# L3's row sums from accumulators, square roots on ScalarE, and a reordered start of L1, in a four-layer kernel

**Trace summary.** How to read it: one execution, slowest core, us unless ns; L and a number is a source line. 1 busy time by engine, 2 the same in 40 slices (tenths; PEclk the granted TensorE clock), 3 DMA queues, 4 the chain that set the end, 5 groups by cost and what they waited for, 6 DMA issues and landing times.

```text
span 2414.7 us, 44438 instructions
## 1 busy us (share of the span) xinstructions
PE 2123.6 (88%) x15150; PEld 1778.8 (74%) x15150; DVE 1866.3 (77%) x3738; ACT 1322.9 (55%) x3140; POOL 1299.5 (54%) x1799
## 2 busy tenths in 40 slices
PE   5969999389999988999997899996899996759996
PEld 2348888278888877888886788885788884337775
DVE  5866665589999989999997677776778885857775
ACT  2213332488888877888884433332454554856662
POOL 4913333589999989999995211110444455721112
PEclk9979999699999999999998999998999998969998
DMA  3201110300000020000001300001000000010001
GB/s 130 83 35 70 70 70 1 126 14 17 14 19 16 19 84 17 18 15 21 14 6 43 86 26 20 27 14 59 8 8 8 8 4 1 1 53 23 21 20 36
DMA packets 38637, 80.07 MB, mean 33 GB/s; under 512 B 5904, under 2 KB 25680, under 8 KB 34480
## 3 DMA queue, kind: packets, MB, share of 16 engines
q1 hardware_dynamic: 38416, 77.24, 9.6%
HBM read 64.65 MB, written 12.58 MB: 32 GB/s over the span
## 4 chain that ended last, share of the span: by engine, by line
PE 58%; POOL 15%; DVE 14%; issue 7%; ACT 5%; DMA 0%; DVEq 0%; SPq 0%; POOLq 0%; ACTq 0%
PE bank L497 7%; PE bank L861 6%; PE bank L1352 4%; PE bank L320 4%; PE bank L877 3%; POOL l_tiny L1687 3%; PE bank L516 3%; PE bank L1367 3%; PE bank L1389 3%; PE bank L2485 3%; POOL l_cat L1738 3%; PE bank L1376 2%; PE bank L1859 2%; PE bank L2468 2%; PE bank L1358 2%
## 5 line engine op out<-in xcount | busy, mean ns | idle before, releaser
L1352 PE MATMUL bank<-l_wr,l_xq 128*128 128x256 f32 (+1 forms) x1024 | 214.7, 353 | 7.4 <-ACT l_raw L1461 7.4
L861 PE MATMUL bank<-m_xr,m_wgr 128*128 128x512 f32 x864 | 209.8, 391 | 1.5 <-DVE m_xr L980 1.5
L1687 POOL TENSOR_TENSOR l_tiny<-l_tiny,l_minus_half 128x6 f32<-128x6 f32 x128 | 175.4, 1370 | 10.7
L861 PEld LDWEIGHTS bank<-m_xr,m_wgr 128*128 128x128 f32 x864 | 157.6, 188 | 31.7 <-issue 2.0
L1352 PEld LDWEIGHTS bank<-l_wr,l_xq 128*128 128x128 f32 x1024 | 159.9, 193 | 25.3 <-issue 8.3
L1389 PE MATMUL bank<-l_wpr,l_cat 128*128 128x256 f32 x1024 | 166.7, 305 | 1.9 <-POOL l_cat L1738 1.9
L1475 ACT ACTIVATE xn_T<-bank,l_head_b,l_head_w 128x512 f32<-128x512 f32 x128 | 99.7, 779 | 117.6 <-PE bank L1400 117.6
L779 POOL TENSOR_TENSOR m_wgr<-m_wg,m_wgr 128x512 fp32r<-128x512 f32 x18 | 23.4, 1299 | 256.1 <-ACT m_wgr L768 255.0
L1619 DVE TENSOR_TENSOR l_raw<-l_raw,l_tiny 128x768 f32<-128x768 f32 x128 | 158.6, 1239 | 0.0
L1367 PE MATMUL bank<-xn_T 128*128 128x128 f32 x1024 | 141.0, 281 | 17.6 <-ACT xn_T L1447 16.0
L1738 POOL TENSOR_TENSOR l_cat<-l_yo,l_eo 128x512 fp32r<-128x512 bf16 x128 | 150.6, 1177 | 4.5 <-DVE l_yo L1563 3.1
(11 more groups left out here) (334 smaller groups left out, 6275.5 us busy)
## 6 DMA issues: line engine op xcount, KB each, us to landing
l_stage<-in_l_w SPq DMA_DIRECT2D x8, 1024.0 KB, 4.8
l_centred<-l_stage SPq DMA_DIRECT2D x6, 1024.0 KB, 4.1
l_stage<-l_centred SPq DMA_DIRECT2D x6, 1024.0 KB, 4.8
m_unsplit<-in_m_w SPq DMA_DIRECT2D x14, 384.0 KB, 3.3
m_wg<-in_m_gu SPq DMA_DIRECT2D x18, 256.0 KB, 2.7
x_norm<-in_ctxT_b SPq DMA_DIRECT2D x32, 128.0 KB, 2.0
l_stage<-in_l_wp SPq DMA_DIRECT2D x4, 1024.0 KB, 4.9
l_saved<-l_xs SPq DMA_DIRECT2D x16, 256.0 KB, 2.0
```

The costliest lines, as they stand in the source:

```text
L861: r = e.matmul(banks[2 * (n % 2) + half][:, :], WGR[:, u % 2, a, k, half, :], XR[:, b, k, cols], start=k == 0 and m == 0, stop=k == KT - 1 ...
L1352: r = e.matmul(to, XQ[:, q % 2, v, k, :], WR[:, j, part, k, h0 * P:h1 * P], start=k == 0 and part == 0, stop=k == KT - 1 and part == 1)
L1687: pool_own.did(e.tensor_tensor(r0, var, minus_half[:, :], ALU.pow))
```

**Old kernel.**

| What | us |
|---|---|
| median of three runs (lowest to highest) | 2413.65 (2410.63 to 2413.9) |
| the profiled execution's own time | 2416.46 |
| its span in the profile | 2414.7 |
| PE busy | 2123.6 (88%) |
| DVE busy | 1866.3 (77%) |
| ACT busy | 1322.9 (55%) |
| POOL busy | 1299.5 (54%) |

**Computes.**

```python
x = x + tanh(g_xattn[1]) * L1_xattn(layernorm(x), ctx, ...)    # norms its input once more
x = x + tanh(g_ffn[2])   * L2_ffn(layernorm(x), ...)           # rmsnorm of its input
x = x + tanh(g_xattn[3]) * L3_xattn(layernorm(x), ctx, ctx, gamma)

def L3_xattn(q, k, v, gamma):          # 8 heads
    qk = einsum('bhdq,bhdl->bhql', qh, kh) * scale
    sm = softmax(qk, axis=-1)
    return gamma * einsum('bhql,bhdl->bhdq', sm, vh).reshape(B, Dv, Lq)
```

**Modification.** In `layernorm` ACT's square root and DVE's reciprocal stand in for POOL's power, with a root taken of a constant ahead of the wait (not in L0). The weight splits that went on beside L1's double norm are reordered: the high parts of the first two weights between the roots, the first low part beside the second norm, the second behind the norming of batch 0; batch 1 is normed ahead of the loop. The splits of the first out weights go from steps 9 to 12 to steps 13 to 16, and two loads from steps 12 and 14 to 17 and 18. In L3 the exponent's accumulator gives the row sums; DVE inverts them and spreads them over 16 columns each, and PE turns that tile into PSUM, where `colm`'s product was. One group of turned probabilities goes from ACT to DVE, and PE makes the next step's first scores ahead of the third group.

```diff
     def newton_rstd(e, var, y, t2, eps, shifted, powered, beside=None):
             e.wait_ge(*powered)
+            dve_own.did(e.reciprocal(y, y))
+            e.wait_ge(*dve_own.all())
             dve_own.did(e.tensor_tensor(t2, y, y, ALU.mult))
...
-            def gpsimd(e):
+            def roots(e):
+                if load_root:
+                    e.activation(ln_t[:, 6, :], ones_row[:, :], ACT.Sqrt)
                 begin(e, ends)
                 e.wait_ge(*shifted(1))
-                e.tensor_tensor(rstd[:, :], var, neg_half[:, :], ALU.pow).then_inc(powered.sem, 1)
+                e.activation(rstd[:, :], var, ACT.Sqrt).then_inc(powered.sem, 1)
+                if between[0]:
+                    between[0](e)
                 if twice:
                     e.wait_ge(*shifted(2))
-                    e.tensor_tensor(y2, var2, neg_half[:, :], ALU.pow).then_inc(powered.sem, 1)
+                    e.activation(y2, var2, ACT.Sqrt).then_inc(powered.sem, 1)
...
# L1
-            LOADS = (0, 1, 4, 5, 12, 14, 75, 76, 78, 79)
+            LOADS = (0, 1, 4, 5, 17, 18, 75, 76, 78, 79)
-            out_at = {9: 0, 10: 1, 11: 2, 12: 3, 81: 4, 82: 5, 83: 6, 84: 7}
+            out_at = {13: 0, 14: 1, 15: 2, 16: 3, 81: 4, 82: 5, 83: 6, 84: 7}
-            stage(scalar=first_weights)
-            ends = layernorm(ends, "twice", transposed=False, beside=(first_low, second_low))
+            ends = layernorm(ends, "twice", transposed=False, beside=(None, first_low), between=(first_high, second_high))
                 norm_x(e, 0)
+                fill_low(e, 1)
                 for part in range(5):
                     quantise_x(e, 0, part)
+                norm_x(e, 1)
...
# L3
-                        for at, weights in ((0, CV), (D, colm)):
-                            for p in range(PAIRS):
...
+                        for p in range(PAIRS):
+                            rows = slice(32 * p, 32 * p + 32)
+                            e.matmul(pacc[b % 2][rows, qt * P:(qt + 1) * P], CV[:, b % 2, o, k, rows],
+                                     PT[:, n % 2, k, 2 * p + o, :], start=o == 0 and k == 0, stop=o == 1 and k == 1)
+                e.wait_ge(*s_inv(n + 1))
+                r = e.transpose(pacc[b % 2][:, D + qt * P:D + (qt + 1) * P],
+                                rinv[:, n % 2, :, :].rearrange("p h d -> p (h d)"), ident[:, :])
...
-                                     bias=negmax[:, n % 2, h:h + 1])
+                                     bias=negmax[:, n % 2, h:h + 1], accum_out=rowsum[:, n % 2, h:h + 1])
...
-                if j < 3:
+                if j < 2:
                     e.copy(to, turned[j % 2][:, :]).then_inc(s_pte.sem, 1)
                 else:
                     e.tensor_copy(to, turned[j % 2][:, :]).then_inc(s_pte_v.sem, 1)
...
-                e.reciprocal(rinv[:, n % 2, :], pacc[b % 2][:, D + qt * P:D + (qt + 1) * P]).then_inc(s_inv.sem, 1)
+                e.tensor_copy(spread[:, n % 2, :], pacc[b % 2][:, D + qt * P:D + (qt + 1) * P]).then_inc(s_spread.sem, 1)
...
+            def invert(e, n):
+                e.wait_ge(*s_exp(2 * n + 2))
+                if n >= 2:
+                    e.wait_ge(*s_pv(n - 1))
+                dve_own.did(e.reciprocal(rowsum[:, n % 2, :], rowsum[:, n % 2, :]))
+                e.wait_ge(*dve_own.all())
+                e.tensor_copy(rinv[:, n % 2, :, :], bc(rowsum[:, n % 2, :], 2, P // HEADS)).then_inc(s_inv.sem, 1)
```

More of the change, by code:

```diff
@@ L114, in build @@
         xnorm = sb(ctx, "x_norm", [P, 4, D])
-        neg_half = sb(ctx, "neg_half", [P, B])
+        ones_row = sb(ctx, "ones_row", [P, B])
         banks = [ctx.enter_context(nc.psum_tensor(f"bank{n}", [P, BANK], F32)) for n in range(8)]
@@ L120, in start @@
             small = signals("small_loaded", 2, 16)
-            half = signals("neg_half_set", 1)
+            set_ = signals("ones_row_set", 1)
             tanh = signals("gates_ready", 1)
@@ L137, in vector @@
             def vector(e):
-                e.memset(neg_half[:, :], -0.5).then_inc(half.sem, 1)
+                e.memset(ones_row[:, :], 1.0).then_inc(set_.sem, 1)
                 e.wait_ge(*small(2))
@@ L146, in start @@
             stage(sync=sync, scalar=scalar, vector=vector)
-            return [half(1), tanh(1), eyeb(1), bn(B)] + [x(1) for x in xload]
+            return [set_(1), tanh(1), eyeb(1), bn(B)] + [x(1) for x in xload]
         def newton_rstd(e, var, y, t2, eps, shifted, powered, beside=None):
@@ L162, in newton_rstd, with layernorm @@
             return e.tensor_tensor(y, y, t2, ALU.mult)
-        def layernorm(ends, kind="once", transposed=True, counted=True, beside=(None, None)):
+        def layernorm(ends, kind="once", transposed=True, counted=True, beside=(None, None), load_root=True, between=(None, None)):
             twice = kind != "once"
@@ L212, in vector @@
                                         ALU.subtract, ALU.mult).then_inc(norm.sem, 1)
-            def gpsimd(e):
+            def roots(e):
+                if load_root:
+                    e.activation(ln_t[:, 6, :], ones_row[:, :], ACT.Sqrt)
                 begin(e, ends)
                 e.wait_ge(*shifted(1))
-                e.tensor_tensor(rstd[:, :], var, neg_half[:, :], ALU.pow).then_inc(powered.sem, 1)
+                e.activation(rstd[:, :], var, ACT.Sqrt).then_inc(powered.sem, 1)
+                if between[0]:
+                    between[0](e)
                 if twice:
                     e.wait_ge(*shifted(2))
-                    e.tensor_tensor(y2, var2, neg_half[:, :], ALU.pow).then_inc(powered.sem, 1)
+                    e.activation(y2, var2, ACT.Sqrt).then_inc(powered.sem, 1)
+                if between[1]:
+                    between[1](e)
             def tensor(e):
@@ L232, in scalar @@
             def scalar(e):
-                begin(e, ends)
+                roots(e)
                 for b in range(B):
@@ L239, in layernorm @@
             if transposed:
-                stage(vector=vector, gpsimd=gpsimd, tensor=tensor, scalar=scalar)
+                stage(vector=vector, tensor=tensor, scalar=scalar)
                 return ends + [done(1), kept(B)]
-            stage(vector=vector, gpsimd=gpsimd)
+            stage(vector=vector, scalar=roots)
             return ends + [done(1)]
@@ L264, in l0_attention @@
             stage(sync=load)
-            ends = layernorm(ends) + [loaded(2)]
+            ends = layernorm(ends, load_root=False) + [loaded(2)]
             toep_in = Slots(signals, "l0_toep_loaded", H, 16, 2)
@@ L790, in first_high @@
                 raise_down(e, 0)
-            stage(sync=sync, scalar=first_high)
-            ends = layernorm(ends, transposed=False)
+            stage(sync=sync)
+            ends = layernorm(ends, transposed=False, between=(first_high, None))
             norm = signals("x_normed", B)
@@ L1245, in fill_high, with first_high, second_high @@
                 e.copy(WR[:, slot, 0, :, :].rearrange("p k c -> p (k c)"), unsplit(f)).then_inc(s_whi.sem, 1)
[L1247 to L1250, removed]
+            def first_high(e):
+                fill_high(e, 0)
+            def second_high(e):
+                fill_high(e, 1)
             def fill_low(e, f):
@@ L1261, in first_low @@
                 fill_low(e, 0)
-            def second_low(e):
-                fill_low(e, 1)
-            stage(scalar=first_weights)
-            ends = layernorm(ends, "twice", transposed=False, beside=(first_low, second_low))
+            ends = layernorm(ends, "twice", transposed=False, beside=(None, first_low), between=(first_high, second_high))
             pquery, pkeys, pt0, pt1, pscore, pprob, pout, pacc = banks
@@ L1674, in vector @@
                         quantise_x(e, (s - 7) // J, 3)
-                    if r == 1 and 1 <= s // J < B:
+                    if r == 1 and 2 <= s // J < B:
                         norm_x(e, s // J)
@@ L2403, in l3_attention @@
             PT = sb(scratch, "l3_pt", [P, 2, KT, HEADS, P])
-            rinv = sb(scratch, "l3_rinv", [P, 2, P])
+            spread = sb(scratch, "l3_spread", [P, 2, P])
+            rowsum = sb(scratch, "l3_rowsum", [P, 2, HEADS])
+            rinv = sb(scratch, "l3_rinv", [P, 2, HEADS, P // HEADS])
             mixed = sb(scratch, "l3_mixed", [P, 2, P])
@@ L2426, in l3_attention @@
             s_ptr = signals("probs_turned", 4 * N)
-            s_pte = signals("probs_kept", 3 * N)
-            s_pte_v = signals("probs_kept_v", N)
+            s_pte = signals("probs_kept", 2 * N)
+            s_pte_v = signals("probs_kept_v", 2 * N)
             s_pv = signals("values", N)
             s_inv = signals("inverse", N)
+            s_spread = signals("l3_spread_kept", N)
             s_mix = signals("l3_mixed", N)
@@ L2463, in turn @@
                 if j >= 2:
-                    e.wait_ge(*s_pte(3 * n + j - 1))
+                    e.wait_ge(*s_pte(2 * n + j - 1))
                 elif n >= 1:
```

(27 more changed lines are left out.)

**Effect.** The kernel now needs 1.4% less time.

The changed kernel takes 2377.16 us (median of 4 runs, 2375.03 to 2379.86) where the kernel before, on the same chip, takes 2412.14 us: a ratio of 0.9856, 95% interval 0.9844 to 0.9869, or 35 us less. That is clear of the noise, but only 1.4%; the forecast 2369 us is 1.9% under the 2413.65 us of the kernel before, so the prediction's word "faster" holds for a saving of this size and not for one of 2% or more. The profiled execution's span is 2377.5 us against 2414.7 us, 37.2 us less.

A forecast was written before the change was run, and what follows sets the result against it. The old work was taken to lie on the chain that ends last in three places: layernorms 18, L1's start 11, L3's loop 19 us, sum 48, trimmed to 45, giving 2369 us, range 2350 to 2390 us.

The forecast's parts named there:

- L3's loop: 32 steps of L3's attention loop: a step falls from 6.6 to 6.0 us, saving 19 us.
- The argument: L3's loop: two steps take 13.2 us, 6.6 us each, bound by PE with a stretch of DVE between.
- The estimate of 0.9 us a step for the old matmuls: L3's loop: PE loses the colm products, 1.6 us of overlapping records, about 0.9 us of real time a step.
- The three engines: L3's loop after the change: PE, DVE and ACT all stand near 5.6 us a step.
- The norms outside L1: Root and small DVE operation replace POOL's 2.9 us power: five single norms, L0's, and L2's double norm save about 18 us.
- some 2.3 us go at each of the five single norms behind L0: Each such norm: a 2.9 us wait for POOL's power becomes about 0.6 us, so some 2.3 us go.
- L1's start: Double norm without powers, loop not waiting for batch 1's norm behind two weight splits: 11 us in all.
- the 5 us that were said: L1's double norm loses its two powers, saving about 5 us.
- the first projected heads: L1: copied at 462.83 us before, expected about 10 us earlier, of which the moved out-weight splits take some back.
- the feared slower case: DVE limits L3 at 6.9 us a step and each norm exposes two table loads: about 2425 us, chance of slower 0.03.
- 1.3 us were said: L0's norm: saves 1.3 us, since a function table has to be loaded in the open.
- The 3 us taken off the forecast sum: Whole kernel: 48 us trimmed to 45 us since near-equal engines wait for each other.

**Why the prediction was right, and where its terms were off.**

The prediction was 2369 us, 2350 to 2390 us, and faster; the kernel took 2377 us, 35 us less than before. The main cause is the matmuls with a 0/1 matrix that TensorE no longer makes in L3 to sum rows: with them put back, unused, and all else as changed, a step of L3's loop goes from 5.99 to 6.82 us, the loop from 208 to 235 us, and the kernel from 0.9856 of the time before to 0.9949, some 22 us. The second cause is the roots: with them and the weight splits that stand beside them, and L3 as before, the kernel took 2399 us where the kernel before took 2411 us.

- L3's loop, forecast at 19 us by a step of 6.0 us: right. The step measured 5.99 us in one pair of steps (as a mean from the eleventh step on, 5.91 us against 6.51 us) and the loop gave 20.1 us; with L3's change alone the kernel took 2396 us against 2411 us. The argument, a step bound by TensorE with a stretch of VectorE between, held as well. That mean stayed at 5.91 us when one of the four groups of turned probabilities went back to ScalarE together with the old order of the scores; that kernel took 2375.7 us, so these two moves gained nothing. The estimate of 0.9 us a step for the old matmuls was right too (1.88 us for 64 against 1.01 us for 32; 0.84 us a step by the loops). Two things were off. The three engines did not all stand near 5.6 us a step: VectorE was busy for 5.2 us and ScalarE for 4.8 us (80.6 and 74.7 of 92 us, in steps of 5.91 us). And on the chain more than half of the saving, 0.68 of 1.24 us in two steps, stands in VectorE's stretch, where the 0.97 us reciprocal left; with the matmuls put back that stretch stayed as short and the loop was still 6.7 us longer than before, so by itself it saved nothing while TensorE had the matmuls to do, and a kernel that keeps the reciprocal and drops the matmuls was not tried.
- The norms outside L1, forecast at 18 us: 15.7 us between the two traces, of which the stages behind them kept less. Each single norm gave 2.45 to 2.5 us, L0's 1.2 and L2's double norm 4.6 us, close to what was said. The step that failed is "some 2.3 us go at each of the five single norms behind L0": at L3's attention nothing went, because what the loop waits for last there is a 0.5 KB load behind 2 MB of factors. With the factors loaded behind the loop that wait fell from 6.1 to 0.5 us, and the kernel's time from 0.9856 of the time before to 0.9827. The norm and its wait were read as one path, and the loads beside it were left out. At L1's ffn 1.6 of the 2.45 us went again: the first twelve matmuls behind the norm took 4.57 us at a granted clock of 0.61, where they had taken 3.01 us at 1.00.
- L1's start, forecast at 11 us: this is the term that was mis-sized, it gave 2.4 us between the two traces, and 3.4 to 5.0 us where other traces of the same L1 codes are compared. The double norm gave the 5 us that were said (4.9), though one of the two 2.29 us weight splits that stood in it now stands behind it. That the first projected heads would be copied about 10 us earlier held also, they were copied 13.3 us earlier. What failed is the step from there to the end of L1: the moved splits took back 8 us by head 4 (with them put back the lead was 10.3 us at head 0 and 10.4 us at head 4), and by the end of L1 a kernel without batch 1 normed ahead and without the moved splits stood at the same place (1310.2 us against 1310.9 us). A lead at the start of a pipeline was counted as time saved at its end.
- Table loads, two in the open at each norm in the feared slower case, came into the open at L0's norm alone, as forecast: there the load takes 1.28 us, VectorE waits 1.64 us for the root, and the norm gave 1.2 us where 1.3 us were said. At the norm ahead of L1 the load and the root of the constant run while PE still works, and the root that counts takes 0.22 us. Behind L3's norm the first exponent waits for a load of 1.28 us, as it did before:

```profile
2141.36 1.28 ACT L2525 ACT_TABLE_LOAD   x1 [12.89 <-DVE l_negmax L2557]
2142.65 0.47 ACT L2525 ACTIVATE l_pr<-bank,l_negmax 128x256 f32<-128x256 f32 x1
```

  This is the timeline of ACT in the changed kernel. The Trainium skill (ScalarE: Activation LUTs, What ACT_TABLE_LOAD costs) gives about 1283 ns for the load and about 1380 ns for a drain with it. The trace has the 1.28 us; the exponent starts 1.29 us behind the load's start, so the drain is not to be seen here, and the measurement decides.

Terms and gains together: 15.7 + 2.4 + 20.1 = 38.2 us, less 1.0 us in the stages between, make the 37.2 us between the spans. The 3 us taken off the forecast sum for engines that wait for each other hid part of the L1 error; it had no row behind it. That the time lies in the range owes something to luck: the range was 40 us wide, about as wide as the saving itself.

**What to carry to other kernels.**

Price a norm, or any step that all engines wait for, together with the loads that the next stage waits for: a large load issued ahead of a tiny one can be the wait that ends last. Matmuls that only sum rows are worth replacing by accumulators where the chain shows them, and the way to know is to put the old matmuls back beside the new work. An earlier first result of a pipeline is no gain until its last result is earlier; read the lead at several places along it.

**What the runs showed of the hardware.**

- An accumulator read on ACT lasts 0.20 us in the records, but exponents of 128x256 in L3 follow each other by 0.45 us with one and by 0.36 us without (median gaps of after and before): 0.09 us of the read is paid, and the rest is hidden. The load on ACT was less than the rows of durations suggested.
- The power on POOL took 2.9 us for 128x16. In L1's double norm, where DVE splits a 128x2048 weight beside each of two powers, it took 2.93 us when it began 0.46 us ahead of the 2.29 us split and 4.88 us when the split had begun 0.17 us ahead of it. Why is not shown. The source view of after shows what DVE still waits for the root in eight norms, 4.5 us in all, where it waited 22.0 us for the power:

```profile
L156 DVE RECIPROCAL ln_rstd<-ln_rstd x8: 252/253/254, 18.6 to 2345.7; 128x16 f32<-128x16 f32 x8
...
  ACT ln_rstd L221: 4.5, 8
```

- A 0.5 KB load landed 6.0 us after its issue behind the 2 MB load, and 2.3 us with that load moved away. The Trainium skill (DMA: Bandwidth & Descriptors, Queues, rings and completion order) says that each DMA engine takes the descriptors of a ring in order, with which the two runs agree.
